# Graph network on one core: 12 instead of 8 tiles of 125 take their source columns by register-addressed copies, now of four bytes

### Which function is being tuned?

```python
# N = 12500 nodes of 128, E = 400000 edges of 64, sorted by dst; H = 64; silu MLPs
h_nodes = mlp2(x, node_W1, node_b1, node_W2, node_b2)
h_edges = mlp2(edge_attr, edge_W1, edge_b1, edge_W2, edge_b2)
msgs = mlp2(concatenate([h_nodes[dst], h_nodes[src], h_edges], -1), msg_W1, msg_b1, msg_W2, msg_b2)
agg = segment_sum(msgs, dst, N) / maximum(counts, 1)[:, None]
upd = mlp2(concatenate([x, agg], -1), upd_W1, upd_b1, upd_W2, upd_b2)
out = layernorm(x + upd) * ln_g + ln_b
result = layernorm(x + out)
```

### What was edited?

The special tiles of a round go from 8 to 12, so 4 more gathers in 117 are replaced by copies, and the columns of a tile are split 62 to 66 between VectorE and ScalarE instead of 53 to 75. Node numbers are multiplied by four once on chip, stored to DRAM, and the lists are loaded from there; a copy takes four bytes at a byte offset instead of one float32 at an element offset. The operands of six copies are prepared together instead of three.

```diff
-SPECIAL = [2, 5, 8, 11, 14, 17, 20, 23]
-COLS = dict(vector=53, scalar=75)
+SPECIAL = [1, 3, 5, 7, 9, 11, 13, 15, 17, 19, 21, 23]
+COLS = dict(vector=62, scalar=66)
...
-LOAD = 32
+LOAD = dict(vector=32, scalar=32)
+LISTED = 656
...
+    byte_list = {who: nc.dram_tensor("bytes_for_" + who, (LISTED * LOAD[who],), I32, kind="Internal").ap() for who in COLS}
...
+    nT_bytes = nT.bitcast(U8)
...
+        def column_bytes():
+            eng.wait_ge(s_cols, 16 * len(COLS))
+            eng.tensor_scalar(all_cols, all_cols, 4, None, ALU.mult).then_inc(s_byte, 1)
...
-    def copied_columns(eng, who, copy, chunk):
+    def copied_columns(eng, who, copy, chunk, part=0, parts=1):
 
         first, last = by(who, chunk), by(who, chunk + 1)
-        _, nodes = nc.values_load_multi_w_load_instructions(
-            lists[who][:, chunk, 0:last - first], engines=[eng.engine], min_val=0, max_val=N - 1,
+        listed = first
+        first, last = first + (last - first) * part // parts, first + (last - first) * (part + 1) // parts
+        _, starts = nc.values_load_multi_w_load_instructions(
+            lists[who][:, chunk, first - listed:last - listed], engines=[eng.engine], min_val=0, max_val=4 * (N - 1),
             skip_runtime_bounds_check_because="an edge's source is a node")
-        of = [nT[:, ds(node, 1)] for node in nodes]
+        of = [nT_bytes[:, ds(start, 4)] for start in starts]
         for j in range(last - first):
-            if j % 3 == 0:
-                for ap in of[j:j + 3]:
+            if j % 6 == 0:
+                for ap in of[j:j + 6]:
                     eng.lower_ap(ap)
             special, at = divmod(first + j, COLS[who])
             at += COLS["vector"] if who == "scalar" else 0
-            end = copy(colbuf[:, special % COLBUF, at:at + 1], of[j])
+            end = copy(colbuf[:, special % COLBUF, at:at + 1].bitcast(U8), of[j])
         return end
...
+    def store_column_bytes(eng):
+        eng.wait_ge(s_byte, 1)
+        for who, words in column_parts():
+            eng.dma_start(byte_list[who].rearrange("(p c) -> p c", p=P), words).then_inc(s_stl, 16)
...
-                          a["cols_" + who][ds(chunk * LOAD, n * LOAD)].unsqueeze(0)).then_inc(done, 16)
+                          byte_list[who][ds(chunk * LOAD[who], n * LOAD[who])].unsqueeze(0)).then_inc(done, 16)
...
     def sync_first(eng):
 
+        eng.wait_ge(s_stl, 16 * len(COLS))
```

More of the change, by code:

```diff
@@ L4 @@
 from contextlib import ExitStack
-F32, I32 = mybir.dt.float32, mybir.dt.int32
+F32, I32, U8 = mybir.dt.float32, mybir.dt.int32, mybir.dt.uint8
 ALU, ACT, AX = mybir.AluOpType, mybir.ActivationFunctionType, mybir.AxisListType
@@ L78, in program @@
     b_table = nc.dram_tensor("b_table", (N, H), F32, kind="Internal").ap()
+    byte_list = {who: nc.dram_tensor("bytes_for_" + who, (LISTED * LOAD[who],), I32, kind="Internal").ap() for who in COLS}
+    assert all(LISTED >= UNITS + LEADIN + ROUND and LISTED * LOAD[who] % P == 0 for who in COLS)
     agg = sb("agg", [P, NPAD], F32)
@@ L116, in program @@
     win_from = upper[:, in_ring:in_ring + UNITS]
-    lists = {who: sb("columns_for_" + who, [1, LEADIN + ROUND, LOAD], I32) for who in COLS}
+    lists = {who: sb("columns_for_" + who, [1, LEADIN + ROUND, LOAD[who]], I32) for who in COLS}
     colbuf = sb("colbuf", [H, COLBUF, P], F32)
@@ L122, in program @@
     hot_ring = sb("hot_ring", [P, HOTS, TILES, W], F32)
+    all_cols = hot_ring[:, :, :, :].rearrange("p s t w -> p (s t w)").bitcast(I32)[:, 0:sum(LISTED * LOAD[who] // P for who in COLS)]
     comb = sb("comb", [P, 2, UE], F32)
@@ L215, in program @@
     lead_in = sem("first_columns_in")
+    s_cols = sem("column_nodes_in")
+    s_byte = sem("column_bytes")
+    s_stl = sem("column_bytes_stored")
     s_nt = sem("nodes_kept")
@@ L238, in program @@
     assert sum(COLS.values()) == P and len(SPECIAL) % COLBUF == 0
-    assert all(by(who, k + 1) - by(who, k) <= LOAD for who in COLS for k in range(ROUND))
+    assert all(by(who, k + 1) - by(who, k) <= LOAD[who] for who in COLS for k in range(ROUND))
     EARLY = BLAG
@@ L295, in sync_nodes @@
         eng.dma_start(src[:, FIRST:], a["src"][:, FIRST:]).then_inc(s_src, 16)
+        store_column_bytes(eng)
     def a_table_stored(eng):
@@ L341, in scalar_nodes @@
                 eng.dma_start(dst[:, :], a["dst"]).then_inc(s_dst, 16)
+                for who, words in column_parts():
+                    eng.dma_start(words, a["cols_" + who]).then_inc(s_cols, 16)
         for to, of in later_loads:
@@ L496, in vector_nodes @@
         steps += [piece_end(1, ALU.min, n) for n in range(len(pieces))]
-        beside = {5: [late_fold], STARTS_AT - 1: [window_starts], STARTS_AT: [window_spread], STARTS_AT + 1: steps[0:2]}
+        beside = {5: [late_fold], STARTS_AT - 1: [window_starts], STARTS_AT: [window_spread], STARTS_AT + 1: steps[0:2] + [column_bytes]}
         for k in range(PAIRS):
@@ L579, in copied_columns, with column_parts @@
             at += COLS["vector"] if who == "scalar" else 0
-            end = copy(colbuf[:, special % COLBUF, at:at + 1], of[j])
+            end = copy(colbuf[:, special % COLBUF, at:at + 1].bitcast(U8), of[j])
         return end
+    def column_parts():
+        at = 0
+        for who in COLS:
+            words = LISTED * LOAD[who] // P
+            yield who, all_cols[:, at:at + words]
+            at += words
+    def store_column_bytes(eng):
+        eng.wait_ge(s_byte, 1)
+        for who, words in column_parts():
+            eng.dma_start(byte_list[who].rearrange("(p c) -> p c", p=P), words).then_inc(s_stl, 16)
     def a_value(r, i):
@@ L1054, in _laid_out @@
         at = [COLS[who] * len(SPECIAL) * k // ROUND for k in range(chunks + 1)]
-        listed = np.zeros((chunks + LEADIN + ROUND, LOAD), part.dtype)
+        listed = np.zeros((LISTED, LOAD[who]), part.dtype)
         for k in range(chunks):
             listed[k, 0:at[k + 1] - at[k]] = part[at[k]:at[k + 1]]
-        d["cols_" + who] = listed.reshape(-1)
+        d["cols_" + who] = listed.reshape(P, -1)
     return {k: np.ascontiguousarray(t) for k, t in d.items()}
```

### Where does the old version spend its time?

One profiled execution on the slowest core, in us unless ns is written; L12 is line 12 of the kernel. 1 busy time (PEld: TensorE's weight loads), 2 busy tenths in 40 slices (PEclk: granted clock), 3 DMA queues, 4 the chain that ended last, 5 costly groups with the idle time before them and its releaser, 6 DMA issues. The chain is left out here.

```text
span 5105.0 us, 93475 instructions
## 1 busy us (share of the span) xinstructions
PE 3293.7 (65%) x16024; PEld 2497.4 (49%) x16024; DVE 2280.7 (45%) x14002; ACT 2438.3 (48%) x17035; POOL 2796.2 (55%) x2948
## 2 busy tenths in 40 slices
PE   3675666756656666666566666667666666666675
PEld 2554545545544555545445454545454454544554
DVE  3344435434444444444444453444453443444435
ACT  3554445444544445444454454445444454444444
POOL 4555555555555555555555555555555555555552
PEclk6666656666666566666665666566565665656656
DMA  5333233333233333323333332333323333332331
GB/s 163 65 71 68 57 71 69 68 71 67 64 64 66 70 71 64 73 59 66 71 69 67 73 68 59 69 66 71 67 62 66 69 67 71 68 68 60 66 69 41
DMA packets 259863, 351.30 MB, mean 69 GB/s; under 512 B 107224, under 2 KB 194119, under 8 KB 249486
## 3 DMA queue, kind: packets, MB, share of 16 engines
q1 hardware_dynamic: 163052, 245.71, 22.1%
q0 software_dynamic: 94624, 99.25, 10.2%
q10 hardware_dynamic: 1666, 1.95, 0.1%
HBM read 333.83 MB, written 12.82 MB: 68 GB/s over the span
## 5 line engine op out<-in xcount | busy, mean ns | idle before, releaser
L715 POOL DMA_INDIRECT b_ring<-b_table,src x2925 | 2773.8, 948 | 2206.0 <-issue 799.4
L580 ACT COPY colbuf<-shared 64x1 f32 x15096 | 1542.2, 187 | 720.0 <-issue 707.3
L615 PEld LDWEIGHTS p_pre<-wa_ring,comb 128*128 128x128 f32 x6250 | 1165.8, 277 | 808.8 <-issue 609.6
L615 PE MATMUL p_pre<-wa_ring,comb 128*128 128x64 f32 x6250 | 1195.6, 362 | 546.5 <-DVE comb L784 323.8
L630 PE MATMUL p_sum<-hot_ring,msg 128*65 128x64 f32 x6250 | 749.6, 296 | 1154.6 <-issue 552.2
L630 PEld LDWEIGHTS p_sum<-hot_ring,msg 128*65 128x65 f32 x6250 | 693.1, 207 | 1491.3 <-issue 710.4
L580 DVE COPY colbuf<-shared 64x1 f32 x10667 | 871.5, 139 | 879.1 <-issue 867.7
L635 ACT ACTIVATE msg<-p_pre 128x320 f32<-128x320 f32 x625 | 273.3, 437 | 1586.5 <-issue 1005.1
L641 ACT ACTIVATE comb<-p_hid,b_e 64x320 f32<-64x320 f32 x1250 | 646.1, 517 | 293.4 <-issue 161.2
L793 DVE TENSOR_TENSOR agg<-agg,p_sum 65x64 f32 x625 | 136.3, 218 | 1452.1 <-remote 955.9
L621 PE MATMUL p_pre<-b_ring,ident 128*128 128x320 f32 (+1 forms) x1250 | 714.5, 669 | 0.0
(11 more groups left out here) (105 smaller groups left out, 619.6 us busy)
## 6 DMA issues: line engine op xcount, KB each, us to landing
e_ring<-in_edgeT SPq DMA_DIRECT2D x250, 320.0 KB
shared<-in_dst_row SPq DMA_DIRECT2D x125, 640.0 KB
b_ring<-b_table,src POOLq DMA_INDIRECT x2925
e_ring<-in_edgeT SPq DMA_DIRECT2D x50, 400.0 KB
shared<-in_dst_row SPq DMA_DIRECT2D x25, 800.0 KB
wa_ring<-a_table SPq DMA_DIRECT2D x625, 16.0 KB
work<-in_xT SPq DMA_DIRECT2D x25, 250.0 KB
work<-in_x SPq DMA_DIRECT2D x25, 250.0 KB
```

What stands on the lines that cost most here:

```text
L580: end = copy(colbuf[:, special % COLBUF, at:at + 1], of[j])
L615: return eng.matmul(p_pre[:, i % 2, k * H:(k + 1) * H], comb[:, i % 2, k * P:(k + 1) * P], wa_ring[:, i % RING, :], start=k == 0, stop=False)
L715: eng.indirect_dma_start(b_ring[:, b_slot(i), k, :], None, b_table, bass.IndirectOffsetOnAxis(ap=src[:, u * TILES + k:u * TILES + k + 1], ...
```

### What were the times without the change?

| | |
|---|---|
| median of 3 runs | 5070.54 us (5069.12 to 5085.0) |
| the profiled execution's own time, and its span | 5106.97 us, 5105.0 us |
| mean granted TensorE clock | 0.631 |
| busy: TensorE, VectorE, ScalarE, GpSimd | 65%, 45%, 48%, 55% |
| DMA | 351.30 MB, mean 69 GB/s |

### Faster or slower?

The kernel now needs 9.5% more time.

The changed kernel took 5555.06 us (median of 9 runs, 5542.51 to 5592.11), the kernel before 5074.04 us (median of 10): a ratio of 1.095, 95% interval 1.0928 to 1.0972. That is 481 us slower, where 5062 us and a range of 4940 to 5180 us had been forecast.

What follows compares the result with a forecast made beforehand. The prediction held no engine full, with nameless stops of several microseconds filling the rest. Its sum was 5071 - 20 + 18 - 10 + 5 = 5064 us; it forecast 5062 us, range 4940 to 5180 us.

Steps and rivals of the forecast that it cites:

- a thirtieth of VectorE's increase: VectorE's column copies: of the 538 us more column time, 18 us were charged to the kernel's time.
- prices fall by a quarter: Column copies on ScalarE and VectorE: byte offsets need no multiplication by four, so 150 and 164 ns a column shrink.
- 37 us less column time: ScalarE's columns: more copies at prices a quarter lower take 37 us less; 10 us credited.
- the 125 us are credited with nothing: GpSimd: 100 of 2925 gathers leave, 125 us of its time; it mostly waits for TensorE, so no gain.
- credit of 20 us for lighter DMA queues: DMA queues: fewer gathers lighten them, which saves some 20 us.
- counts of copies and gathers: Columns grow from 15096 to 19800 on ScalarE, 10667 to 18600 on VectorE; 100 of 2925 gathers go.
- the rival that the prediction named for the slower side: ScalarE's columns before L635: unchanged copy cost, a third of 705 us on the path, about 5300 us; slower side 0.38.
- two transfers for the lists made on chip: Ahead of the first round: two added transfers cost about 5 us.

### Why was the prediction wrong?

The main cause of the slowdown is the number of register-addressed copies, some 8050 more on VectorE and 4830 more on ScalarE. With twelve tiles and the byte form in place, but nearly the copies of before, the kernel ran at 0.971 of the kernel before; VectorE's additional copies alone took it to 1.052, 406 us more; ScalarE's took it to the measured 1.095, about 219 us more. The ledger, in us of 5074: byte form -8, fewer gathers with more products -138, VectorE's copies +409, ScalarE's +219, together +482. It closes by construction, since each entry is the difference of two ratios; the second and the last are known to some 40 us each.

- **"VectorE's columns hold 1% of the chain and ScalarE's 5%, so a thirtieth of VectorE's increase is charged": this step failed, and it decides the outcome.** It came to 18 us; measured were 406. The 1% is a share of the span, of which that chain covers only 33%, back to 3431 us of 5105; of the covered part VectorE's columns hold 3.2%, about the thirtieth that was charged, and ScalarE's 16.2%. So the size of the share was about right, and what failed is its use: a share of the path before does not price an addition. With the copies added, VectorE's columns rose from 1.1% to 12.4% of the chain over the stretch from 4500 to 5105 us. VectorE had become late for TensorE: with VectorE's further copies alone, TensorE's waits for VectorE's operand rose from 243.0 to 493.1 us in 3000.
- **"If the multiplication by four is one of about four instructions of a column, prices fall by a quarter": failed.** The register operations were already fused, one bundle of 93 ns on VectorE to three columns, so what went was a sixth of a bundle a column and no instruction that a column had for itself. The byte form alone measured 0.998 of the kernel before. ScalarE was to get 37 us less column time, credited with 10 us, and got 1093 us more; VectorE was to get 538 us more and got 1035.
- **What a column costs was only half seen.** The prediction priced a copy by busy time and the idle time ahead of it. Not named was what the engine's queue does for it: the load of a unit's addresses into registers grew from 1342 to 2319 ns on VectorE and from 1495 to 1964 ns on ScalarE. The kernel before with only that load made longer took 216 us more; with 18 more semaphore increments in a unit, 211 us more; with 1023 us more of engine time, only 106 us more. In these single runs, work in the queues cost more than time on the engines.
- **"GpSimd is not on the path, the 125 us are credited with nothing": the size failed.** Fewer gathers, with the copies held at nearly their old number, brought 138 us (known to some 40), about as much as the 100 gathers take (948 ns and 0.30 us of issue each). That TensorE's record shows no idle time before the product with gathered rows did not show that gathers are free. By which way they reach the end was not found: GpSimd still stood idle for 2223.2 us there, against 2206.0 before, and in that run's chain, whose shares add up to 99%, no line of GpSimd stands either. TensorE's stops without a named cause, and those put down to an unknown queue, fell from 442.5 us with the byte form alone to 298.0 us with fewer gathers too, from 1000 to 4000 us of one profile each. The credit of 20 us for lighter DMA queues is contained in the 138.
- **The counts of copies and gathers were nearly right**, and so was the direction of the rival that the prediction named for the slower side (copies at their full price, a third of ScalarE's on the path, 5300 us). It looked for it on ScalarE only; two thirds came from VectorE. Of VectorE's 1035 us of additional column time 406 reached the end, of ScalarE's 1093 about 219.
- The two transfers for the lists made on chip, charged with 5 us, can't cost much: with them and the old number of copies the kernel measured 0.998.

Open is how a copy's price divides among engine time, instructions and load. The three single runs add up to 10.4% of the 12.4%, and none had two of them together.

### What carries over to other kernels?

Before work is moved onto engines that look half idle, add up the shares of the chain: if they don't reach the span, read it over a stretch that it covers, and even then don't scale an addition by the share that the same line has now, as an engine with slack can run out of it. Price a register-addressed instruction by its queue too, that is by the load of its registers and the number of instructions; here a longer load alone cost 216 us and more instructions alone 211 us, but 1023 us of engine time only 106 us. And test the two halves of a trade apart: the gathers given up were worth 138 us, the copies taken on cost 628 us.

### What did the runs show of the hardware that was not expected?

Queue instructions count even when the engine is busy less than half of the time (VectorE 45%), and now and then they get slow. The chain of the kernel before, from 4590 us; L524 and L525 are a wait and the mark behind it on VectorE:

```profile
4590.66 0.70 DVEq L524
4591.36 0.71 issue
4592.08 0.70 DVEq L525
...
4594.18 0.70 DVEq L525
4594.88 0.08 issue
4594.96 0.16 DVE rstd L886
4595.12 0.47 issue
```

Shortly after, at 4598.41, the same L525 takes under 0.01 us. In such a stretch most waits, marks and the pauses between them last 0.70 us each, while VectorE's own operation lasts 0.16 us. Copies then come one by one: in the trace after the change ScalarE's start at 2694.31, 2695.03, 2695.74 and 2696.46 us, where elsewhere 24 of them take 2.38 us.

Long stops come at the same places of many rounds. Of the longest pieces of the chain after the change, from 2680 to 3250 us, these come again in each of three rounds:

```profile
2691.02 9.02 another core or an unknown queue
...
2749.32 6.17 issue
...
2801.14 4.82 issue
...
2912.03 9.19 another core or an unknown queue
...
2971.28 5.49 issue
...
3022.26 4.84 issue
...
3131.45 8.99 another core or an unknown queue
...
3189.98 6.15 issue
...
3240.25 4.80 issue
```

9 us every 220 us, the length of a round, and then stops 58 to 59 us and 109 to 110 us later. The whole chain has fourteen such pieces of 8.9 to 9.4 us in 25 rounds, and thirteen of them have a stop of 4.6 to 6.2 us behind them, 57 to 60 us later. This points to places in the program and not to data. The slow stretches lie in these stops: ScalarE's four single copies above fall into the first piece of 9 us. There the DMA engines were full (98% from 2691 to 2694 us), but they were at 12% from 2749 to 2752 us, where single copies are as slow; so full DMA engines can't be the cause of all of them. The Trainium skill, "Runtime: NRT & Kernel Launch", section "Instruction fetch mechanics", says that a taken branch whose target is not in the fetched window forces a fetch before execution goes on. TensorE's 9 us are not its jump back to the start of the loop body: they stand ahead of the last sums of a round (L660 at 2700.08 us, for 1.36 us), and the first matmuls of the next round (L755 at 2701.24 us) follow these without a stop. No run here tells whether instruction fetch makes the stops and the slow stretches; their cause stays open.

A ScalarE copy of 64x464 took 577 ns, one of 64x1 187 ns: 464 times the data for three times the time. The Trainium skill, "Advanced Engine Details and Errata", section "The Read-Write Bubble", advises large tiles, because memory latency is exposed between instructions of ScalarE and VectorE; these numbers agree with the advice.
